# Decay network of a graph kernel's first edge loop on two halves of a visit, tanh and exp at the head of the last layer

**Trace summary.** How to read it: one execution, slowest core, us unless ns; L and a number is a source line. 1 busy time by engine, 2 the same in 40 slices (tenths; PEclk the granted TensorE clock), 3 DMA queues, 4 the chain that set the end, 5 groups by cost and what they waited for, 6 DMA issues and landing times. The chain is left out here.

```text
span 7807.8 us, 117490 instructions
## 1 busy us (share of the span) xinstructions
PE 4721.5 (60%) x26407; PEld 3515.9 (45%) x26407; DVE 4481.7 (57%) x13238; ACT 665.0 (9%) x1645; POOL 4507.1 (58%) x4785
## 2 busy tenths in 40 slices
PE   1367777622222245555546666673799999509965
PEld 0256666512222244455525555531455555307744
DVE  7733333352233245555557777757566666649967
ACT  0011111100000000000010000012011111101122
POOL 0067777657777767777727777710566666205631
PEclk9955555555555567777768888876555555559977
DMA  1032222235555545555525555512888898504420
GB/s 60 18 113 53 52 52 52 64 110 150 149 149 149 140 139 159 153 161 156 158 89 150 148 150 149 148 43 89 225 247 250 247 249 248 134 6 120 123 52 12
DMA packets 954095, 998.71 MB, mean 128 GB/s; under 512 B 402155, under 2 KB 715699, under 8 KB 953579
## 3 DMA queue, kind: packets, MB, share of 16 engines
q1 hardware_dynamic: 663683, 490.72, 23.8%
q0 software_dynamic: 173296, 438.96, 19.5%
q10 hardware_dynamic: 117024, 68.06, 2.8%
HBM read 816.09 MB, written 181.12 MB: 128 GB/s over the span
## 5 line engine op out<-in xcount | busy, mean ns | idle before, releaser
L1156 DVE TENSOR_SCALAR l_hot<-iota,rel 128x128 f32<-128x128 f32 x3328 | 773.2, 300 | 875.8 <-PE l_sums L1340 675.4
L1126 POOL DMA_INDIRECT l_ks<-kvm,l_idx x832 | 787.6, 947 | 441.0 <-issue 327.4
L1126 POOL DMA_INDIRECT l_msg<-hs,l_idx x832 | 845.6, 1016 | 291.9 <-issue 215.2
L1126 POOL DMA_INDIRECT l_xs<-x,l_idx x832 | 808.9, 972 | 348.7 <-issue 223.8
L1126 POOL DMA_INDIRECT l_kvs<-kv,l_idx x832 | 804.9, 967 | 283.3 <-issue 224.9
L801 POOL DMA_INDIRECT sorted_rows<-l_rows,l_to_i x832 | 806.9, 970 | 267.0 <-issue 223.1
L851 PE MATMUL l_q<-l_slab,l_pt 128*128 128x128 bf16 x2496 | 303.7, 311 | 771.4 <-DVE l_pt L747 765.0
L997 PE MATMUL l_backs<-l_low,l_back 128*128 128x128 f32 x2080 | 400.8, 352 | 561.1 <-DVE l_low L962 558.8
L2082 PE MATMUL l_q<-l_slab,l_pt 128*128 128x256 bf16 x2496 | 682.4, 412 | 0.0
L851 PEld LDWEIGHTS l_q<-l_slab,l_pt 128*128 128x128 bf16 x2496 | 249.0, 144 | 826.2 <-DVE l_pt L747 537.0
L997 PEld LDWEIGHTS l_backs<-l_low,l_back 128*128 128x128 f32 x2080 | 340.8, 249 | 618.0 <-DVE l_low L962 615.9
(11 more groups left out here) (395 smaller groups left out, 8602.7 us busy)
## 6 DMA issues: line engine op xcount, KB each, us to landing
l_ea<-in_ea SPq DMA_DIRECT2D x416, 256.0 KB
l_places<-rel_rows SPq DMA_DIRECT2D x624, 128.0 KB, 3.5
l_back<-sorted_rows SPq DMA_DIRECT2D x260, 264.0 KB, 3.4
v_rows<-l_ks ACTq DMA_DIRECT2D x208, 256.0 KB, 5.1
l_v<-v_rows SPq DMA_DIRECT2D x208, 256.0 KB
l_slab<-q_parts SPq DMA_DIRECT2D x416, 96.0 KB
l_slab<-x_parts SPq DMA_DIRECT2D x208, 96.0 KB, 3.4
l_slab<-m_parts SPq DMA_DIRECT2D x208, 96.0 KB
```

The costliest lines, as they stand in the source:

```text
L1126: return eng.indirect_dma_start(out=out, out_offset=None, in_=table, in_offset=bass.IndirectOffsetOnAxis(ap=idx, axis=0))
L1156: made = eng.tensor_scalar(hot[:, slot(b), k, :], net.iota[:, :], place, None, ALU.is_equal)
```

**Old kernel.**

| what | value |
|---|---|
| time, median of 3 runs | 7813.6 us (7812.06 to 7823.24) |
| the profiled execution: its own time, span | 7809.48 us, 7807.8 us |
| busy share of the span: TensorE, VectorE, GpSimd, ScalarE | 60%, 57%, 58%, 9% |
| mean granted TensorE clock, of full speed | 0.657 |
| first gather to last gather of the first edge loop | about 400 to 1519 us |
| stage before the last layer's edge loop, first instruction to the loop's first | 5480.4 to 5494.3 us |
| logits | 6735.6 to 6792.3 us |

**Reference program.**

```python
dec_in = jnp.concatenate([edge_time[:, None], et], axis=-1)              # 2 values per edge
decay_raw = jnp.tanh(jax.nn.relu(dec_in @ Wd1 + bd1) @ Wd2 + bd2)        # 2 -> 64 -> 8
decay = jnp.exp(decay_scale[None, :] * decay_raw)
euclid = euclid * decay
...
hyp = -hyp_beta[None, :] * man_dist * decay
logits = alpha * euclid + (1.0 - alpha) * hyp
```

**Change tried.** The decay network of a visit runs on two halves of 256 edges side by side: the 12 input rows of each half lie on 24 partitions, Wd1 stands twice in a block-diagonal 24x128, so one product gives 64 hidden rows for each half; Wd2 stands twice in 128x16, so two products replace four. The bias row goes out of the network. The first product runs one visit ahead and the second stands before the visit's sums, with two buffers each. The bias, tanh, scale and exp move from logits() to the block at the head of the last layer's edge loop.

```diff
+HALF = UNIT // 2
...
-        tb = n.sb("tb", [WB, R, UNIT], BF16)
-        w3 = n.sb("w3", [3, P])
-        cut3 = n.sb("cut3", [3, 3, P], BF16)
-        wd1 = n.sb("wd1", [WB, P], BF16)
-        wd2 = n.sb("wd2", [P, H])
-        hid = n.sb("hid", [P, UNIT])
+        tb = n.sb("tb", [2 * WB, R, HALF], BF16)
+        w3 = n.sb("w3", [3, HID])
+        cut3 = n.sb("cut3", [3, 3, HID], BF16)
+        wd1 = n.sb("wd1", [2 * WB, P], BF16)
+        wd2 = n.sb("wd2", [P, 2 * H])
+        hid = n.sb("hid", [P, 2, HALF])
...
-        ph, pd = n.ps("ph", [P, UNIT]), n.ps("pd", [P, K4, H])
-        hot_in, summed, sums_free, tb_in, hid_in = (n.sems(s, R) for s in ("hot_in", "summed", "sums_free", "tb_in", "hid_in"))
+        ph = [n.ps(f"ph{b}", [P, HALF]) for b in range(2)]
...
-                eng.wait_ge(zeroed, 3)
-                eng.dma_start(w3[0:1, 0:HID], dram["L3_gnn_Wd1"][0:1, :]).then_inc(loaded, 16)
-                eng.dma_start(w3[2:3, 0:HID], dram["L3_gnn_Wd1"][1:2, :]).then_inc(loaded, 16)
-                eng.dma_start(w3[1:2, 0:HID], dram["L3_gnn_bd1"].rearrange("(o d) -> o d", o=1)).then_inc(loaded, 16)
-                eng.dma_start(w3[1:2, HID:HID + 1], dram["one"].rearrange("(o d) -> o d", o=1)).then_inc(loaded, 16)
-                eng.dma_start(wd2[0:HID, :], dram["L3_gnn_Wd2"]).then_inc(loaded, 16)
-                eng.dma_start(wd2[HID:HID + 1, :], dram["L3_gnn_bd2"].rearrange("(o d) -> o d", o=1)).then_inc(loaded, 16)
+                eng.wait_ge(zeroed, 2)
+                eng.dma_start(w3[0:1, :], dram["L3_gnn_Wd1"][0:1, :]).then_inc(loaded, 16)
+                eng.dma_start(w3[2:3, :], dram["L3_gnn_Wd1"][1:2, :]).then_inc(loaded, 16)
+                eng.dma_start(w3[1:2, :], dram["L3_gnn_bd1"].rearrange("(o d) -> o d", o=1)).then_inc(loaded, 16)
+                for half in range(2):
+                    eng.dma_start(wd2[half * HID:(half + 1) * HID, half * H:(half + 1) * H], dram["L3_gnn_Wd2"]).then_inc(loaded, 16)
                 eng.wait_ge(cut, 1 + SPLIT_STEPS)
 
                 rows = [(0, 0), (0, 1), (0, 2), (0, 0), (0, 1), (0, 0)]
                 rows += [(1, c) for c in range(3)] + [(2, c) for c in range(3)]
-                for to, (of, c) in enumerate(rows):
-                    eng.dma_start(wd1[to:to + 1, :], cut3[of:of + 1, c, :]).then_inc(placed, 16)
-                eng.wait_ge(placed, 16 * WB)
+                for half in range(2):
+                    for to, (of, c) in enumerate(rows):
+                        eng.dma_start(wd1[half * WB + to:half * WB + to + 1, half * HID:(half + 1) * HID], cut3[of:of + 1, c, :]).then_inc(placed, 16)
+                eng.wait_ge(placed, 16 * 2 * WB)
...
-                        eng.dma_start(tb[:, s, :], net.parts[0:WB, bass.ds(units[b] * UNIT, UNIT)]).then_inc(tb_in[s], 16)
-                eng.wait_ge(dec_in, turn_count(net, eng) * TV)
+                        for half in range(2):
+                            eng.dma_start(tb[half * WB:(half + 1) * WB, s, :],
+                                          net.parts[0:WB, bass.ds(units[b] * UNIT + half * HALF, HALF)]).then_inc(tb_in[s], 16)
+                n_turns = turn_count(net, eng)
+                for b in range(R):
+                    eng.wait_ge(dec_in[b], n_turns * (TV // R))
                 mark(eng, net.marks)
                 eng.dma_start(dec_rows, dec[:, :, :].rearrange("p t h -> p (t h)")).then_inc(dec_out, 16)
...
-                        eng.wait_ge(pd_in, v)
+                        eng.wait_ge(pd_in[past(i, b, 2)[0]], past(i, b, 2)[1])
                         mark(eng, net.marks)
-                        eng.activation(hid[:, :], ph[:, :], ACT.Relu).then_inc(relu, 1)
-                        eng.wait_ge(pd_in, v + 1)
-                        eng.wait_ge(dec_in, v)
+                        eng.activation(hid[:, b % 2, :], ph[b % 2][:, :], ACT.Relu).then_inc(relu[slot(b)], 1)
+                        eng.wait_ge(pd_in[slot(b)], nth(i, b) + 1)
                         mark(eng, net.marks)
-                        eng.activation(dec[:, bass.ds(units[b] * K4, K4), :], pd[:, :, :], ACT.Copy).then_inc(dec_in, 1)
+                        eng.activation(dec[:, bass.ds(units[b] * K4, K4), :].rearrange("p (a j) h -> p j a h", a=2),
+                                       pd[b % 2][:, :, :].rearrange("p j (a h) -> p j a h", a=2), ACT.Copy).then_inc(dec_in[slot(b)], 1)
 
             @block.tensor
             def _(eng):
-                for i in turns(eng, turn_count(net, eng)):
+                def hide(i, b):
+                    s = slot(b)
+                    two_before, done = past(i, b, 2)
+                    eng.wait_ge(tb_in[s], nth(i, b) * 32 + 32)
+                    eng.wait_ge(relu[two_before], done)
+                    eng.matmul(ph[b % 2][:, :], wd1[:, :], tb[:, s, :], start=True, stop=True).then_inc(hid_in[s], 1)
+
+                def decay(i, b):
+                    s = slot(b)
+                    two_before, done = past(i, b, 2)
+                    eng.wait_ge(relu[s], nth(i, b) + 1)
+                    eng.wait_ge(dec_in[two_before], done)
+                    for j in range(2):
+                        mm = eng.matmul(pd[b % 2][:, j, :], hid[:, b % 2, j * P:(j + 1) * P], wd2[:, :], start=True, stop=True)
+                    mm.then_inc(pd_in[s], 1)
+
+                hide(0, 0)
+                for i, final in rolling(eng, last_turn(net, eng)):
                     for b in range(TV):
-                        v, s = i * TV + b, slot(b)
-                        eng.wait_ge(tb_in[s], nth(i, b) * 16 + 16)
-                        eng.wait_ge(relu, v)
-                        eng.matmul(ph[:, :], wd1[:, :], tb[:, s, :], start=True, stop=True).then_inc(hid_in[s], 1)
+                        s = slot(b)
+                        decay(i, b)
+                        for visit in later(i, b, 1, final):
+                            hide(*visit)
                         eng.wait_ge(hot_in[s], nth(i, b) + 1)
                         eng.wait_ge(sums_free[s], nth(i, b))
                         eng.wait_ge(got[s], nth(i, b) * 64 + 64)
                         for k in range(K4):
                             mm = eng.matmul(sums[s][:, :], msg[:, s, k, :], hot[:, s, k, :], start=(k == 0), stop=(k == K4 - 1))
                         mm.then_inc(summed[s], 1)
-                        eng.wait_ge(relu, v + 1)
-                        eng.wait_ge(dec_in, v)
-                        for k in range(K4):
-                            mm = eng.matmul(pd[:, k, :], hid[:, k * P:(k + 1) * P], wd2[:, :], start=True, stop=True)
-                        mm.then_inc(pd_in, 1)
...
+        bias, decay_scale = n.sb("bias", [P, H]), n.sb("decay_scale", [P, H])
+        raw, biased, bent = n.sem("raw"), n.sem("biased"), n.sem("bent")
+        every = [P, NU * K4, H]
...
                 eng.dma_start(wk[0:32, :], dram["L3_gnn_Wt"]).then_inc(loaded, 16)
                 eng.dma_start(wk[32:33, :], dram["L3_gnn_bt"].rearrange("(o d) -> o d", o=1)).then_inc(loaded, 16)
+                eng.dma_start(bias[:, :], everywhere(dram["L3_gnn_bd2"], H)).then_inc(raw, 16)
+                eng.dma_start(decay_scale[:, :], everywhere(dram["L3_gnn_decay_scale"], H)).then_inc(raw, 16)
+                eng.dma_start(dec[:, :, :].rearrange("p t h -> p (t h)"), dec_rows).then_inc(raw, 16)
                 for t in range(2):
                     eng.dma_start(wk[34 - t:35 - t, :], dram["L3_gnn_rel_k"][t:t + 1, :]).then_inc(loaded, 16)
                 eng.dma_start(rel[:, :], dram["L3_gnn_rel_q"]).then_inc(loaded, 16)
...
                 split(eng, steps, rel[:, :], cut2[:, 0, :], cut2[:, 1, :], cut2[:, 2, :])
+                eng.wait_ge(raw, 48)
+                eng.tensor_tensor(dec[:, :, :], dec[:, :, :], bc(bias[:, :].unsqueeze(1), every), ALU.add).then_inc(biased, 1)
+                eng.wait_ge(bent, 1)
+                eng.tensor_tensor(dec[:, :, :], dec[:, :, :], bc(decay_scale[:, :].unsqueeze(1), every), ALU.mult).then_inc(biased, 1)
+
+            @block.scalar
+            def _(eng):
+                eng.wait_ge(biased, 1)
+                eng.activation(dec[:, :, :], dec[:, :, :], ACT.Tanh).then_inc(bent, 1)
+                eng.wait_ge(biased, 2)
+                eng.activation(dec[:, :, :], dec[:, :, :], ACT.Exp)
...
-                for c, name in enumerate(("decay_scale", "logit_alpha", "hyp_beta")):
+                for c, name in ((1, "logit_alpha"), (2, "hyp_beta")):
                     eng.dma_start(small[:, c, :], everywhere(dram["L3_gnn_" + name], H)).then_inc(loaded, 16)
-                eng.dma_start(dec[:, :, :].rearrange("p t h -> p (t h)"), dec_rows).then_inc(loaded, 16)
-                eng.wait_ge(loaded, 64)
+                eng.wait_ge(loaded, 32)
 
             @block.scalar
             def _(eng):
-                eng.wait_ge(loaded, 64)
-                eng.activation(dec[:, :, :], dec[:, :, :], ACT.Tanh).then_inc(act, 1)
```

(38 more changed lines are left out.)

**Effect.** The kernel needs nearly the same time, 0.23% more.

The changed kernel took 7837.67 us (median of 16 runs), the kernel before 7821.33 us (16 runs beside them): a ratio of 1.0023, 95% interval 1.0015 to 1.0031, so about 18 us slower, between 12 and 24. The profiled execution after took 7837.33 us, its span is 7835.6 us. Its span is 27.8 us longer than the one before, more than the medians differ. About 11 us of that arise in stages that the change doesn't touch: the stretch from the end of the first edge loop to the last layer's head took 3954.9 us here and 3941.7 before, and 3945.2 to 3956.1 in the other six profiles, whether their first edge loop is the old or the new one. This stretch is left out of what follows.

What follows compares the result with a forecast made beforehand. It took GpSimd's gathers to set the first edge loop's pace, with costs and gains at stage ends: 7.3 + 3.8 - 5.7 - 22.9 + 27.5 = +10 us on 7813.6. It predicted 7823 us, range 7809 to 7838.

Steps and rivals of the forecast that it cites:

- setup: Before the first edge loop: 24 placement transfers instead of twelve, +7.6 us, less 0.3 for the dropped load.
- start: First edge loop's start: GpSimd fills four visits ahead instead of five; 5.0 us lost, 1.2 regained, +3.8.
- tail: End of the first edge loop: the last decay comes before the last sums, about 5.7 us sooner, -5.7.
- logits: Logits: load, Tanh and a product go, ending near 6769.4 instead of 6792.3 us, -22.9.
- head: Last layer's head: after the load, add 7.1, Tanh 5.75, product 7.1 and Exp 5.75 in a row, +27.5 us.
- the steady loop: First edge loop, 900 to 1500 us: GpSimd's gathers set the pace; cheaper decay products lengthen TensorE's waits and bring nothing.
- the named way to the other side: First edge loop: 832 gathers at 947 ns instead of 1016 save 57 us, kernel about 7767; faster by over 0.2%: 0.10.
- The visit lost (5.0) and the 1.2 regained: First edge loop's start: one visit of 5.0 us lost, 1.2 us regained by the shorter Relu and products.
- a change within 0.2%: Whole kernel: chance 0.64 of a time within 0.2%, against 0.10 faster and 0.26 slower by more.
- The two table loads forecast in the logits: Logits from 6735.6 us: a table load, a Sqrt and another table load, ahead of small steps and four products.

Runs made afterwards that it cites:

- the new network alone: Only the first edge loop changed against the kernel before, last layer's head and logits as before, bias of Wd2 left out: 7824.79 us against 7814.94, ratio 1.0015.

**Why the prediction was half right.**

The change made the kernel 0.23% slower, about 18 us, and the main cause is this: work that stood in no engine's way was traded for work at the heads of stages, where every engine waits. The last layer's head grew by 28.8 us (16.6 to 45.4 us up to its first gather), while the logits shrank by 22.8 (57.3 to 34.5). The largest single piece is the bias sum that used to be a row of a matrix product: with its load it takes 10.4 us of the head (a stage of 42.8 us with it, 32.4 without). With that sum and its load left out the ratio to the kernel before was 1.0003 instead of 1.0023. The first edge loop pays too: its setup grew by 7.3 us and its start lost about 5, while its tail won 5.0. With placements on two queues, the first turn's sums ahead of its second product and the bias sum left out, the kernel took 7802.15 us, 0.9986 of before. The kernels without the bias sum leave the bias out of the computation: they show its price and are no replacement.

The prediction summed +7.3 (setup), +3.8 (start), -5.7 (tail), -22.9 (logits) and +27.5 us (head) to +10. The steps that failed are the sizes of three of these terms: the head (27.5, measured 28.8), the loop's start (3.8, measured 5.3) and the tail (-5.7, measured -5.0).

- That the steady loop gains nothing: right. GpSimd gathered 454 times in 600 us (456 before), TensorE's wait for the rows went from 134.6 to 257.5 us.
- That the gathers might shorten with a quieter TensorE, the named way to the other side: it didn't happen. They took 1015 ns on average with the new network alone, 1016 before.
- That twelve more placements cost 7.6, less 0.3: right, +7.3. Issued by two engines, the 24 placements left the setup only 0.2 us longer than before.
- That the new order loses 3.8 us at the start: mechanism right, size too small. GpSimd fills free slots and then stands still until the first sums free one; this stop went from 21.63 us after 20 gathers to 26.93 after 16, so 5.3 us (the 16 gathers ahead of it took 0.3 us longer too). With the first turn's sums ahead it was 21.76 us after 20 again. The visit lost (5.0) and the 1.2 regained were as said: from the first Relu to the end of the stop it took 4.6 us instead of 5.9. What the sum had left out is that the first Relu itself came 1.9 us later behind the first gather, mostly because ScalarE's 49 blank stores took 43.44 us to issue instead of 41.80. They took 42.8 to 43.4 us in all six kernels with the new loop and 41.8 to 41.9 in the two with the old one, so this comes with the new network; which part of it is the cause was not tested.
- That the tail wins 5.7 us: it won 5.0. Against the last gather the decay store left 6.2 us sooner, more than said, but the next stage began 13.6 us behind the store instead of 12.4. That was so in all six kernels with the new loop (13.6 to 13.8) and in neither with the old one (12.4); why was not tested.
- That the logits lose 22.9 us: right, 22.8.
- That the head pays 27.5 us: it paid 28.8. The forecast let the chain of sum, Tanh, product and Exp begin when the load of dec lands, 13.9 us into the stage. The load did land about then, 14.2 us in, but VectorE had to finish five small steps first, on a small load that had been issued behind the large one and landed with it; the first pass began 15.3 us into the stage.
- That a change within 0.2% was the likeliest: wrong, the ratio is 1.0023. With the three terms at their measured sizes (1.5 more at the start, 1.3 at the head, 0.7 at the tail) the sum is near +13.5, or 0.17%, and the measured +18 has an interval of 12 to 24. So every mechanism and sign stood, the sum was a quarter too small against its own terms, and all three misses lay on the costly side. That the measured 7837.67 us lies inside the range, whose end is 7838, is luck: the kernel before took 7821.33 us beside it, and not the 7813.6 that the forecast started from. The 4 to 5 us between 13.5 and 18 stay open. They are within the interval, and the stretch between the two touched places, where all kernels run the same stages, differed by up to 14 us from profile to profile.

The two table loads forecast in the logits came as 1.28 us each. The Trainium skill, page "ScalarE: Activation LUTs", section "What ACT_TABLE_LOAD costs", gives about 1283 ns for the load and 2.66 us for a whole switch with a drain. The trace agrees with the first; the Sqrt began 0.01 us behind the load, on a ScalarE that had been idle, and no drain shows.

**What to carry to other kernels.**

Ask first which engine sets the pace of the loop: where it is the one that gathers, making the others cheaper was worth nothing here, while the one-row transfers, the pass over a whole array and the change of order at the loop's start were paid nearly in full. A chain moved from one exposed place to another earns only what it no longer waits for; add what the move forces into it, and look which small loads end up behind the big one. Terms that a new scheme puts outside the network, like a bias, should be priced where they land.

**What the runs showed of the hardware.**

- A pass of 128x6656 fp32 took 7.07 to 7.09 us on VectorE and 5.75 us on ScalarE, wherever in the kernel it stood.
- In the changed kernel's profile GpSimd was slower by 0.3 to 0.5% in rows that the change doesn't touch: a cast of 128x512 took a median 616 ns against 613, a gather of the last layer an average 949 against 947. Profiles of the other kernels had 613 to 615 and 946 to 947. The gathers of the first edge loop took 1015 to 1020 ns on average in the four kernels that run it in the same way, and the loop went from 1123.5 to 1127.5 us with them, so a stage of 1100 us can't be compared to better than about 4 us between two profiles.
- Loads of one queue landed together when a small one was issued behind one of 3.4 MB: rel, 1 KB, was used 2.6 us after the stage's start before the change, and 14.1 us after it with the large load ahead of it.
- One more small load ahead of the 3.4 MB one went with a later landing: 12.2 to 12.6 us after its issue in the three kernels that load the bias (128x8) at the last layer's head, 10.8 to 11.0 in the three that run that stage without it.
- A cast of 2x128 on VectorE took 3.81 us (3.89 with the new network alone) where it began during GpSimd's memset of 128x7488, and ended 0.1 us behind it; where it began after the memset had ended it took 0.21 us.
